# Cross-attention block on one core: ScalarE's copy of the raw outputs placed between two exponentials, and the turns of maxima and outputs one key tile later

## The edit

`take_o` stands between the two exponentials of step 1 of each unit, where it stood behind both. The step constants of the two turns, of the turn back and of the output projection are one higher. The constants also set the order of the banks of the ring (`ORDER`) and, two steps further on, ScalarE's copies of what was turned. Nothing is computed otherwise, and the number of instructions is the same.

```diff
-    MX_STEP, O_STEP, OT_STEP, Y_STEP = 3, 4, 8, 11
+    MX_STEP, O_STEP, OT_STEP, Y_STEP = 4, 5, 9, 12
...
                     for hb in range(2):
 
+                        if t == 1 and hb == 1 and not (i == 0 and g == 0):
+                            take_o(G * i + g - 1, (g - 1) % 2)
                         act.wait_ge(s2_ready, 2 * step + hb + 1)
                         act.activation(pt[0:r, slot, hb * BANK:(hb + 1) * BANK], bank(step_bank(g, t, hb))[0:r, :], ACT.Exp).then_inc(exp_done, 1)
-                    if t == 1 and not (i == 0 and g == 0):
-                        take_o(G * i + g - 1, (g - 1) % 2)
```

## The computation

```python
def _L0_xattn_ref(query, key, value, attn_mask, Wq, bq, Wk, bk, Wv, bv, Wo, bo):
    q = _split_heads(query @ Wq + bq)          # 16 heads of 8
    k = _split_heads(key @ Wk + bk)
    v = _split_heads(value @ Wv + bv)
    scores = jnp.einsum('bhqd,bhkd->bhqk', q, k) / math.sqrt(HEAD_DIM)
    scores = scores + attn_mask[None, None, :, :]
    ...
    attn = jax.nn.softmax(scores, axis=-1)
    ctx = jnp.einsum('bhqk,bhkd->bhqd', attn, v)
    return ctx.transpose(0, 2, 1, 3).reshape(...) @ Wo + bo

x = x + jnp.tanh(g_xattn[0]) * _L0_xattn_ref(_layernorm(x), ctx_1024, ctx_1024, mask_SxS2_fk0, ...)
x = x + jnp.tanh(g_ffn[0]) * _L0_ffn_ref(_layernorm(x), ...)
```

## Where the time went without the edit

| | before |
|---|---|
| time, median of 3 | 752.53 us |
| profiled execution | 754.67 us |
| its span | 752.9 us |
| TensorE busy | 632.2 us (84%) |
| VectorE busy | 616.7 us (82%) |
| ScalarE busy | 557.3 us (74%) |
| chain that ended last | TensorE 40%, VectorE 39%, ScalarE 7% of the span |

### Profiler output for the unedited kernel

The page is one execution under the profiler, slowest core; times in us unless marked ns, Lnnn a source line. Parts: engine busy times, 40 slices in busy tenths (PEclk is TensorE's granted clock), DMA queues, the critical chain, the costliest instruction groups (busy, mean ns, idle before and its releaser), DMA issues.

```text
span 752.9 us, 16996 instructions
## 1 busy us (share of the span) xinstructions
PE 632.2 (84%) x6821; PEld 275.4 (37%) x6821; DVE 616.7 (82%) x729; ACT 557.3 (74%) x1120; POOL 230.2 (31%) x357
## 2 busy tenths in 40 slices
PE   0456585625999999999999999999999999998997
PEld 0334363401333333333333333333333333332477
DVE  5898388649799999999999999999999899995131
ACT  0344374600899999999999999999999899998452
POOL 1983044031242324223333322432422252242100
PEclk9968779755899999999999999999999999999899
DMA  7115996994025213323422423342243323200001
GB/s 243 54 34 148 329 273 192 279 216 99 2 49 116 59 46 66 70 45 70 107 47 45 91 51 60 67 91 45 46 92 68 63 47 89 46 2 2 2 21 37
DMA packets 74565, 66.02 MB, mean 88 GB/s; under 512 B 9051, under 2 KB 63363, under 8 KB 74486
## 3 DMA queue, kind: packets, MB, share of 16 engines
q1 hardware_dynamic: 72822, 64.80, 35.6%
q10 hardware_dynamic: 1664, 0.12, 0.2%
HBM read 43.79 MB, written 20.79 MB: 86 GB/s over the span
## 4 chain that ended last, share of the span: by engine, by line
PE 40%; DVE 39%; ACT 7%; DMA 6%; issue 4%; SPq 2%; POOL 2%; POOLq 0%; DVEq 0%; ACTq 0%
DVE mx_part L873 27%; PE ps L1183 16%; PE ps L1165 9%; PE ps L1115 8%; ACT pt L747 6%; DMA k_scr<-k_pool 4%; DVE v_op L844 2%; PE ps L1223 2%; PE ps L1236 2%; DVE k_pool L846 1%; SPq L380 1%; DMA x_all<-in_x 1%; PE ps L1140 1%; DVE k_pool L848 1%; DVE mx_neg L880 1%
## 5 line engine op out<-in xcount | busy, mean ns | idle before, releaser
L873 DVE TENSOR_REDUCE mx_part<-ps 128x2 f32<-128x800 f32 (+1 forms) x512 | 479.0, 986 | 43.6 <-PE ps L1115 35.8
L747 ACT ACTIVATE pt<-ps 128x512 f32<-128x512 f32 (+1 forms) x832 | 451.9, 596 | 62.8 <-PE ps L1165 49.5
L1183 PE MATMUL ps<-pt,v_op 128*32 128x256 f32 (+1 forms) x3328 | 268.5, 394 | 6.8 <-issue 5.9
L1115 PE MATMUL ps<-k_op,q_ops 54*128 54x400 bf16 (+1 forms) x1024 | 179.4, 347 | 27.4 <-POOL work L543 16.8
L1165 PE MATMUL ps<-q_ops,k_op 54*128 54x256 bf16 (+1 forms) x1664 | 164.5, 277 | 5.8 <-ACT pt L747 1.6
L1115 PEld LDWEIGHTS ps<-k_op,q_ops 54*128 54x128 bf16 x1024 | 49.7, 94 | 149.2 <-DVE mx_part L873 76.7
L1183 PEld LDWEIGHTS ps<-pt,v_op 128*32 128x32 f32 (+1 forms) x3328 | 66.8, 108 | 99.5 <-ACT pt L747 51.4
L1165 PEld LDWEIGHTS ps<-q_ops,k_op 54*128 54x128 bf16 (+1 forms) x1664 | 57.3, 96 | 102.5 <-ACT pt L747 82.8
L557 POOL CAST mx_bf<-mx_t 8x128 bf16<-8x128 f32 x32 | 9.0, 281 | 246.0 <-ACT mx_t L713 246.0
L1062 PE MATMUL ps<-work,w_qkv 128*128 128x512 f32 (+1 forms) x64 | 32.7, 597 | 40.0 <-ACT work L670 29.3
L579 POOL TENSOR_TENSOR o_inv<-work,one_neg 128x8 f32<-128x8 f32 x32 | 52.6, 1643 | 20.1 <-ACT work L728 17.6
(11 more groups left out here) (158 smaller groups left out, 517.1 us busy)
## 6 DMA issues: line engine op xcount, KB each, us to landing
k_scr<-k_pool SPq DMA_DIRECT2D x24, 400.2 KB, 5.7
k_op<-k_scr SPq DMA_DIRECT2D x64, 150.1 KB
k_op<-k_scr SPq DMA_DIRECT2D x64, 100.1 KB
work<-in_ctx SPq DMA_DIRECT2D x8, 768.0 KB
v_scr<-v_op SPq DMA_DIRECT2D x8, 768.0 KB
q_ops<-q_scr SPq DMA_DIRECT2D x128, 48.0 KB
v_in<-v_scr SPq DMA_DIRECT2D x8, 768.0 KB
k_op<-k_scr SPq DMA_DIRECT2D x64, 50.0 KB
```

The lines of the kernel that those rows point to most:

```text
L747: act.activation(pt[0:r, slot, hb * BANK:(hb + 1) * BANK], bank(step_bank(g, t, hb))[0:r, :], ACT.Exp).then_inc(exp_done, 1)
L873: nc.vector.tensor_reduce(mx_part[:, g % 2, :, pr, qt, n], ps[:, 2 * (c % 2):2 * (c % 2) + 2, 0:hi - lo], AX.X, ALU.max).then_inc(s1_done, 1)
L1115: m = nc.tensor.matmul(outs[hb], q1_op[half(hb, 0, KR), slot, pr, qt * P:(qt + 1) * P], kv_k[half(hb, 0, KR), slot, pr, lo:hi], start=(arm ...
L1183: m = nc.tensor.matmul(bank(PV_BANK)[32 * h:32 * h + 32, 0:S], v_op[0:r, g, t, h, :], pt[0:r, (KT * g + t) % 4, (h % 2) * BANK + (h // 2) ...
```

## Measured

The kernel now needs 0.57% more time.

The kernel after takes 756.62 us (median of 4 runs, 755.95 to 757.69) against 752.68 us before (median of 4, one run more than above): a ratio of 1.0057, 95% interval 1.0039 to 1.0074. It is slower, by 3.9 us. On another occasion, beside one of the experiments, it took 757.25 against 752.69 us, 1.0054 (1.0037 to 1.0071).

The account below looks back on a forecast made before the run. No engine was taken to be far ahead: TensorE, VectorE and ScalarE hold each other up through the ring of three banks and the maxima's two pairs. 7 + 1 - 2 = 6 us off gave 746.5 us, range 740 to 753 us.

Parts of the forecast that it names:

- the gain at the maxima: Turn of the maxima, one key tile later: its wait for VectorE's last reduction goes, 0.23 x 31 units, about 7 us.
- 2 us of it turning into other waits: Attention units: part of the 7 us from the maxima becomes other waits, 2 us taken back.
- VectorE's starving: After the turn of the maxima: VectorE starves for the next chunk, most of its 13.3 us.
- The earlier copy: Unit's start: copy some 0.3 us sooner, first multiplication with the values too; at most some 8 us, 1 us counted.
- the projection had no term: Output projection, one key tile later: the prediction's sum gives it no gain or loss of its own.
- The way to the other side: Copy delays second exponential by 0.39 us, ring passes it on in 31 units: 12 lost, 7 gained, 757.5 us; slower 0.16.

## Review

### Why the prediction was wrong

The attention runs in units, one for each sequence and each group g = 0 to 3 of four heads, with 13 key tiles each. "Four units" below is the time from ScalarE's copy of the raw outputs in a unit with g = 1 to the same copy four units later, and the length of one unit is the time from its copy to the next.

**The main cause.** The forecast was 746.5 us, 6 us less than before; the kernel took 756.62, 3.9 us or 0.57% more than before. The loss comes from two of the moves together: the copy of the raw outputs ahead of the second exponential, and the output projection at the last key tile of the unit with g = 0. With just these two moves, and the three turns left where they were, the kernel took 758.02 us (1.0059 times before); with the projection alone put back it took 753.46 (1.0012, the interval holds 1), and with the copy put back behind both exponentials in only the one unit of four that follows the projection, 752.94 (1.0011, the interval holds 1).

**How it works.** The scores go through a ring of three banks, two per key tile. By the order of the banks in the code, the scores of a tile ordinarily need only the first exponential of the tile before, because the third bank is spare. Where a turn or the projection takes a bank between two tiles, the next scores need both exponentials. With the projection at the last tile this falls on the scores that TensorE issues first in the next unit; they need both exponentials of that unit's second tile, and just between these two the change had put the copy. The copy in turn waits for the old unit's last multiplication, which TensorE issues behind the projection. So projection (0.71 us), last multiplication (0.64), copy (0.38), exponential (0.59) and scores stand one behind the other: ScalarE was idle for 0.80 us, TensorE for 0.72, VectorE for 0.90. Four units took 65.29 us instead of 64.61; times 8 that is 5.4 us, and the measured times differ by 3.9 and 4.6 us on the two occasions (intervals of 2.9 to 5.6 and 2.8 to 5.3 us). The stretches ahead of the first copy and from the last unit's copy on differ from run to run as well. No run separates the two things that the projection does there, taking the spare bank and holding back the last multiplication.

**The first step that failed: the gain at the maxima.** The wait of the turn of the maxima, 0.23 us per unit and about 7 us in all, was to come off the time, with 2 us of it turning into other waits. The wait did go, but nothing came off: with the four constants moved alone it was gone too, the kernel took 753.09 us (1.0009 of before, the interval holds 1), and units with g = 2 took 15.85 us as before. It had stood in the shadow of another wait. Here is the stretch around it in the timeline of the kernel before (L1140 the turn, L713 ScalarE's copy of the maxima, L1165 the next scores, L747 their exponentials):

```profile
422.02 0.27 PE L1140 MATMUL ps<-ident,mx_neg 128*8 128x128 f32 x1 [0.23 <-DVE mx_neg L880]
...
422.80 0.25 ACT L713 ACTIVATE mx_t<-ps 8x128 f32<-8x128 f32 x1
...
422.97 0.39 PE L1165 MATMUL ps<-q_ops,k_op 54*128 54x256 bf16 x4
...
423.40 1.08 ACT L747 ACTIVATE pt<-ps 128x512 f32<-128x512 f32 x2 [0.35 <-PE ps L1165]
```

And the same stretch in the timeline of the kernel after (the exponentials are L749 now):

```profile
425.11 0.27 PE L1140 MATMUL ps<-ident,mx_neg 128*8 128x128 f32 x1
...
425.87 0.25 ACT L713 ACTIVATE mx_t<-ps 8x128 f32<-8x128 f32 x1
...
426.04 0.39 PE L1165 MATMUL ps<-q_ops,k_op 54*128 54x256 bf16 x4
...
426.47 1.08 ACT L749 ACTIVATE pt<-ps 128x512 f32<-128x512 f32 x2 [0.35 <-PE ps L1165]
```

In both, ScalarE turns to the maxima right behind both exponentials (422.80, 425.87); the scores start 0.17 us later, and ScalarE idles 0.35 us until its next exponential. The bank that the turn takes sets this, and the turn takes it on any tile. In the kernel before, the turn's 0.23 us were over by 422.02 us, before the scores' own condition was met, and so they did not delay the scores.

The Trainium skill, Perfetto Trace Analysis, section Optimization Strategy, says that the same gap, repeating on the engine that should be saturated, can mean that there is too little SBUF or PSUM for the next tile. The trace agrees as far as it goes: the 0.35 us come back in each unit, behind the turn that takes a bank of three. No run here had a fourth bank.

**VectorE's starving was laid to that wait.** The prediction took most of the 13.3 us that VectorE waits for chunks as a consequence of the turn's wait. With the turns moved alone and that wait gone, VectorE waited more, 18.8 us, and four units took 64.64 us against 64.61. With the projection put back and all else as changed it waited 18.2 us, and four units took 64.53. Waits of this size on VectorE cost nothing here.

**The earlier copy was rightly held small.** The prediction had the copy start some 0.3 us sooner and counted 1 us for it, because the ring makes TensorE wait for ScalarE's next exponential anyway. In a unit with g = 2 the copy did come 0.37 us sooner after the old unit's last multiplication (0.71 us after its start instead of 1.08). With the copy alone the kernel took 752.33 us (0.9998 of before), and TensorE's 4.5 us of waiting in 18 multiplications became 4.1 us in 18 issues of scores. Those 18 are three units of four; the unit from whose rows the prediction worked, with g = 2, has no such wait, so some 6 us and not 8 stood there to be won.

**The second step that failed: the projection had no term.** The change moves four constants, and the prediction's sum put the projection's at nothing without a reason. It lands at the unit's end, beside the moved copy; that could be read from the order of the banks in the code and from the projection's 0.71 us in the trace. With the copy it cost the whole loss, 0.68 us in four units.

**The way to the other side was named, but with the wrong reach.** The prediction had the copy delay the second exponential by its 0.39 us and the ring pass that on in all 31 units: 12 us lost against 7 won, 757.5 us. The kind was right, but three units of four pass nothing on, and with the copy alone nothing was lost. Neither the 12 nor the 7 us took place; that their difference lies near the measured time is luck.

### What to carry to other kernels

A wait in a profile is worth its time only if nothing else ends as late: look for what releases the next instruction once the wait is gone, here two exponentials through a ring with one spare bank. When an operation is moved ahead of another on the same engine, list for each place what the overtaken one releases, separately for those turns of the loop where an extra item shares the buffers. The copy moved alone took 752.33 us and the four constants alone 753.09, neither told apart from before, but together they took 756.62: try moves apart and together.

### What the runs showed that was not expected

TensorE's busy share stayed at 96.6% to 96.7% while its matmuls in 100 us fell from 1196 to 1180: in this kernel the share follows the waits too little to show a loss of 1%. The Trainium skill, Perfetto Trace Analysis, section Identifying the Most-Contended Engine, warns that the busy share of matmuls is not a good measure of how close a kernel is to roofline. The two counts point the same way, though for another use, the comparison of two kernels.

The granted clock between 700 and 720 us was 0.85 on the mean in the profile of before, 1.00 in the first profile of after and 0.83 in the second. In the profile of before it stood at 0.50 (1.2 of 2.4 GHz) from 700 to 706 us, behind a run of small transposes and products for the feed-forward weights, and the eight matmuls of a multiplication with the values took 1.08 us there instead of 0.64. The first profile of after has the same run of work, up to 704.6 us, and the clock stayed at 1.00 behind it. The two profiles of the same kernel after had spans of 754.2 and 757.7 us: of these 3.5 us, 1.5 had arisen by the first copy of the raw outputs (207.20 and 208.71 us), and 1.9 arose in the last unit (23.09 and 24.97 us between its two copies). So a single span could hide most of the loss, while the distance between two copies came out at 65.29 and 65.31 us.
